# The first attention layer of a two-layer language model: from a loop over pairs of batches to unrolled pairs whose streams stand half a period apart

## The chip, the cores and the metric

The kernel runs on one core of a Trainium2 chip. Its time is the device time of one execution in microseconds, median of three runs: 3958.7 us (3956.8 to 3961.78). One more execution was profiled.

## The reference, cut to what matters

Eight sequences of 512 tokens with 256 features go through an embedding and two layers. The change is in the first attention. `hidden` is the layer norm of the embedded tokens; 16 heads of 16 features; seven overlapping windows of 128 tokens (stride 64); 64 convolved tokens and 64 learned ones as global keys.

```python
local = _sliding_window_attention(hidden_states)
glob = _compressed_global_attention(hidden_states, global_memory, conv_w, conv_b)
bcast = _information_broadcast(hidden_states)
gate = jax.nn.sigmoid(jnp.concatenate([local, glob], axis=-1) @ mix_w + mix_b)
mixed = gate * local + (1.0 - gate) * glob + bcast
return mixed @ out_w + out_b
```

The result is added to the embedded tokens; the sum (h1), its layer norm (x1) and four routing scores per token (s) are stored for the next part. `_information_broadcast` is linear and circular in the tokens, so it is a product with a circulant matrix.

## The kernel before

The program is embed, layer0_attention, local_attention, grouped_attention, experts (with layer 1 in it), one after another, each with its own buffers and semaphores. Only layer0_attention (L164) changes.

It loads twelve constants on the SP queue, waits for all of them, and then runs a hardware loop (`nc.Fori`) of four turns. Each turn is a block of its own on all engines and handles two batches, called streams, k = 0 and 1; a barrier stands between turns and the semaphores are cleared. Within a turn each engine's instructions for one stream are a Python generator that yields a stage number; `side_by_side` (L96) always issues the generator with the smallest stage next, so both streams go through the same stages in step. The order on each engine's queue is fixed by this, and an instruction that waits holds all behind it.

The stages of one batch:

- Load h (L310), layer norm on VectorE (L808, L371) into xp. ScalarE copies two token tiles (L518), TensorE turns them (L593), the convolution gives 64 global tokens (L601).
- DIFF: TensorE multiplies xp by the circulant matrix, tokens on partitions (L612), VectorE copies the result to bc (L417).
- GTURN, TURN: each number is split into three bf16 parts. Of each token tile j, SA is written by ScalarE (the high part, L537) and VectorE (L382 to L384), SB by GpSimd (the high part, L350, L351) and VectorE (the lower parts, L398, L401). TensorE turns both, half of the heads at a time (L642, L651), ScalarE copies to aT (L525), VectorE to bT (L389). TensorE multiplies with the global tokens (L632) and VectorE takes the maxima (L408). SHIFT: their negatives are split, turned (L661) and sent by three small DMAs into bT.
- UNIT: 11 units (seven windows, four global tiles), each in two halves of 8 heads: score products (L679, L681) into psA, one exponential on ScalarE over 1024 columns (L549), value products (L703) into psO; after two halves a copy (L444), a turning (L716), a reciprocal and a scaled copy (L451 to L457). Each stream has one psA of two banks, one psO and one psX, together all eight banks.
- GATES, for each of the four token tiles: turn local and global rows (L737), copy (L556), multiply by mix_w with tokens on partitions (L746), add the bias (L474), sigmoid (L564), mix (L477, L483 to L485), turn (L759), copy (L571), multiply by out_w (L768), add to h (L490, L491).
- SCORE: layer norm of h (L808, L574, L501), turn (L776), copy (L578), score product (L781), copy (L505), three stores.

## Time and profile before

| | |
|---|---|
| median of three runs | 3958.7 us |
| profiled execution, its own time | 3960.39 us |
| its span | 3958.7 us |
| TensorE busy | 3334.8 us (84%) |
| its weight loads | 2210.2 us (56%) |
| VectorE, ScalarE | 1788.1 us (45%), 1665.2 us (42%) |
| GpSimd | 359.8 us (9%) |
| mean granted TensorE clock | 0.926 |

Busy times are sums over the whole program; the weight loads overlap the products. The granted clock is a share of 2.4 GHz.

### The profile page before, as it was taken

The numbers are of one execution on the slowest core, as the hardware profiler recorded it, in microseconds if no ns is written. First come the engines' busy times: TensorE is split into PE (matmuls) and PEld (weight loads), VectorE is DVE, ScalarE is ACT, GpSimd is POOL, SyncE is SP. The second block draws the span as 40 slices with busy tenths as digits, with TensorE's granted clock in tenths as the row PEclk, the third lists the DMA queues.
The fourth block names the chain that finished last, engine by engine and source line by source line (L and its number), as shares of the span: only waits on it lengthen the run. The fifth ranks groups of instructions, "written<-read, shape, count | busy, mean of one in ns | idle before, by whom it ended". The sixth has DMA issues, their size and how long they took to land. (4 is left out here: it accounts for less than half of the span.)

```text
span 3958.7 us, 60135 instructions
## 1 busy us (share of the span) xinstructions
PE 3334.8 (84%) x22539; PEld 2210.2 (56%) x22539; DVE 1788.1 (45%) x5223; ACT 1665.2 (42%) x3914; POOL 359.8 (9%) x368
## 2 busy tenths in 40 slices
PE   2868768686999999998999999998799995997990
PEld 1646556573666666665565555565455453665660
DVE  3656556555666667763445444444234342000002
ACT  0534445353766676554455444454143331221210
POOL 3000000001112211210000000000001011000006
PEclk9888979798999999999999999999899997998995
DMA  6010000103222112113000000000101000212206
GB/s 222 9 44 2 31 21 20 31 11 105 50 54 52 50 50 53 48 40 117 27 4 25 27 27 25 20 9 21 61 27 33 11 17 16 101 55 78 88 11 180
DMA packets 150111, 185.26 MB, mean 47 GB/s; under 512 B 26993, under 2 KB 122524, under 8 KB 148800
## 3 DMA queue, kind: packets, MB, share of 16 engines
q1 hardware_dynamic: 142144, 166.48, 13.8%
q0 software_dynamic: 7680, 14.75, 1.4%
q8 instruction: 206, 3.38, 0.4%
q14 instruction: 81, 0.66, 0.1%
HBM read 92.27 MB, written 54.69 MB: 37 GB/s over the span
## 5 line engine op out<-in xcount | busy, mean ns | idle before, releaser
L1240 ACT ACTIVATE E<-sm,nm 128x256 f32<-128x256 f32 (+1 forms) x512 | 240.2, 472 | 246.7 <-DVE nm L1178 246.4
L1325 PE MATMUL psR<-zT,wqk 128*128 128x512 f32 x512 | 248.7, 610 | 1.1 <-ACTq L1221 1.1
L2640 DVE TENSOR_TENSOR eo<-psO,b 128x256 f32<-128x256 f32 x64 | 27.2, 425 | 492.3 <-PE psO L2610 492.3
L2629 ACT ACTIVATE hT<-psA,b 128x512 f32<-128x512 f32 x128 | 88.0, 687 | 332.5 <-PE psA L2599 332.5
L2599 PE MATMUL psA<-xT,w 128*128 128x512 f32 x512 | 226.6, 601 | 1.3 <-ACT xT L2621 1.3
L2610 PE MATMUL psO<-w,hT 128*128 128x256 f32 x1024 | 225.3, 381 | 1.6 <-ACT hT L2629 1.6
L2610 PEld LDWEIGHTS psO<-w,hT 128*128 128x128 f32 x1024 | 193.2, 190 | 30.9 <-ACT hT L2629 3.2
L549 ACT ACTIVATE E<-psA 128x1024 f32<-128x1024 f32 x176 | 179.9, 1024 | 62.0 <-PE psA L679 35.3
L2176 POOL DMA_INDIRECT disp_dram<-x,put x64 | 63.4, 991 | 1538.0 <-DVE put L2296 1520.9
L1178 DVE CUSTOM_DVE_ANT_0 sm<-psS,mask 128x256 f32<-128x256 f32 (+1 forms) x512 | 169.6, 387 | 65.3 <-PE psS L1342 42.7
L1534 PE MATMUL psR<-uT,wkv 128*128 128x384 f32 x512 | 194.6, 505 | 2.7 <-ACT wkv L1694 2.7
L1540 PE MATMUL psR<-wkv,uT 128*128 128x512 f32 x384 | 183.9, 603 | 0.0
L1894 PE MATMUL psS<-kT,qT 64*64 64x129 f32 (+2 forms) x1536 | 117.5, 408 | 66.4 <-issue 52.3
L2599 PEld LDWEIGHTS psA<-xT,w 128*128 128x128 f32 x512 | 98.7, 193 | 120.2 <-issue 117.3
L1861 ACT ACTIVATE E<-psS,nm 128x129 f32<-128x129 f32 (+1 forms) x256 | 104.5, 421 | 137.6 <-DVE nm L1806 137.5
L1342 PE MATMUL psS<-qk 64*128 64x256 f32 (+1 forms) x1024 | 132.8, 378 | 21.1 <-DMA qk<-rot 19.6
L1189 DVE TENSOR_TENSOR E<-E,rr 128x1024 f32<-128x1024 f32 (+1 forms) x128 | 139.8, 1092 | 4.4
L1125 POOL TENSOR_TENSOR rot<-prod 128x512 f32<-128x512 f32 x64 | 81.5, 1274 | 648.2 <-DVEq L1155 648.1
L1342 PEld LDWEIGHTS psS<-qk 64*128 64x128 f32 x1024 | 83.7, 188 | 93.1 <-issue 62.8
L1360 PEld LDWEIGHTS psO<-eT,v 128*64 128x64 f32 x1792 | 95.3, 136 | 70.5 <-issue 70.5
L1325 PEld LDWEIGHTS psR<-zT,wqk 128*128 128x128 f32 x512 | 88.2, 192 | 79.8 <-issue 75.0
L1833 DVE TENSOR_TENSOR E<-E,rr 128x258 f32<-128x258 f32 (+2 forms) x192 | 127.5, 692 | 4.4
(382 smaller groups left out, 6885.1 us busy)
## 6 DMA issues: line engine op xcount, KB each, us to landing
qk<-rot SPq DMA_DIRECT2D x512, 64.0 KB, 2.0
w<-ew_dram SPq DMA_DIRECT2D x16, 1024.0 KB, 8.9
h<-h_dram SPq DMA_DIRECT2D x24, 512.0 KB, 5.3
disp_dram<-blank SPq DMA_DIRECT2D x4, 2048.0 KB, 15.7
x<-x_dram SPq DMA_DIRECT2D x16, 512.0 KB, 4.3
xd<-disp_dram SPq DMA_DIRECT2D x8, 1024.0 KB, 5.4
eo_dram<-eo SPq DMA_DIRECT2D x8, 1024.0 KB, 6.6
h_dram<-h_emb SPq DMA_DIRECT2D x8, 512.0 KB, 5.8
```

Of the source, the lines that this page charges most:

```text
L549: nc.scalar.activation(EX[k][:, i % 2, :], psA[:, :, :].rearrange("p q n -> p (q n)"), ACT.Exp, scale=HD ** -0.5).then_inc(w.exp_done, 1)
L1178: last = nc.vector.tensor_tensor_reduce(sm[:, k, q, 2 * P - w:], psS[:, q % 2, c0 + 2 * P - w:c0 + 2 * P], mask[:, 2 * P - w:], 1.0, -NEG, ...
L1189: nc.vector.tensor_tensor(e, e, rr[:, k, :, None].to_broadcast([P, 4, w]), ALU.mult).then_inc(en_ready, 1)
L1240: last = nc.scalar.activation(E[:, k, q, 2 * P - w:], sm[:, k, q, 2 * P - w:], ACT.Exp, bias=nm[:, k, q:q + 1], scale=-1.0, accum_out=rs[: ...
L1325: last = nc.tensor.matmul(ps, w, zT[:, b % 2, c, :], start=(c == 0), stop=(c == 1))
L1342: last = nc.tensor.matmul(psS[:, q % 2, c0:c0 + w], qk[r, u % 2, 0, q // 2, P * n:P * n + P], qk[r, u % 2, 1, q // 2, k0:k0 + w], start=Tr ...
L1534: last = nc.tensor.matmul(ps[:, 0:CTX], wkv[:, g, c, P * hp:P * hp + P], uT[:, c, :], start=(c == 0), stop=(c == 1))
L1540: last = nc.tensor.matmul(ps, uT[:, c, P * t:P * t + P], wkv[:, g, c, INNER + 512 * n:INNER + 512 * n + 512], start=(c == 0), stop=(c == 1))
L1833: last = nc.vector.tensor_tensor(e, e, rr[:, k, 2 * i:2 * i + 2, None].to_broadcast([P, 2, n]), ALU.mult)
L1894: last = nc.tensor.matmul(psS[o, a, c0:c0 + n], qT[r, g, 2 * m + i, q0:q0 + NQ], kT[r, 2 * m + i, g, 0:n], start=True, stop=True, tile_pos ...
L2599: last = nc.tensor.matmul(psA[:, n % 4, :], w1[:, k % 2, c, P * n:P * n + P], xT[:, i % 2, c, :], start=(c == 0), stop=(c == 1))
L2610: last = nc.tensor.matmul(psO[:, q % 2, 0:C], hT[:, i % 2, n, P * t:P * t + P], w2[:, k % 2, n, :], start=(n == 0), stop=(n == HC - 1))
```

## The change

- The loop over pairs is unrolled into one block. `merge_turns` merges eight generators (four turns, two streams) on each engine. Its key is not the stage but a due time: `when` maps a stage to microseconds by a table, adds 160 per turn and 80 for stream 1. A generator of a later turn may thus be ahead of one of an earlier turn, and the second stream stands half a period behind. Semaphores are never cleared in the stage; waits count on from past turns (`Past`).
- h has two buffers per stream; the load of the next batch and its statistics stand inside the unit loop of the batch before.
- The loads of h are the first DMAs. The constants have two semaphores; TensorE first waits for five of them (identity, convolution, memory), the rest are waited for later.
- The copy of two token tiles goes to a buffer XN that holds all four, two by ScalarE, two by GpSimd. GpSimd also adds the output bias to h and writes the lower parts of SB.
- The gates have features on partitions: local and global rows are turned for all four tiles at once into psA, psO and psX, then products of 512 token columns, a sigmoid with the bias as a per-partition operand, and the circulant product with XN as weights, in the same layout, straight from PSUM into the sum. No turning of the mixed tile is needed ahead of out_w.
- The turning of the negated maxima moves behind the second half unit.

```diff
+def merge_turns(batch, when, turns):
+
+    running = {(turn, k): batch(k, turn) for turn in range(turns) for k in range(STREAMS)}
+    due = {(turn, k): (when(k, turn, next(running[turn, k])), turn, k) for turn, k in running}
+    while due:
+        turn, k = min(due, key=due.get)
+        try:
+            due[turn, k] = (when(k, turn, next(running[turn, k])), turn, k)
+        except StopIteration:
+            del due[turn, k]
...
+        CYCLE, LAG = 160, 80
+        DUE = ((CONV, 0), (TURN, 16), (UNIT, 60), (GATES, 115), (CONV + PERIOD, CYCLE))
+
+        def when(k, turn, stage):
+            lap = (stage - CONV) // PERIOD
+            at = stage - lap * PERIOD
+            for (x0, t0), (x1, t1) in zip(DUE, DUE[1:]):
+                if x0 <= at <= x1:
+                    return CYCLE * (turn + lap) + LAG * k + t0 + (at - x0) * (t1 - t0) / (x1 - x0)
...
+                def batch(k, turn):
+                    w, past, b = sig[k], Past(turn), turn * STREAMS + k
+                    if turn:
+                        yield UNIT + 5 - PERIOD
+                        if turn >= 2:
+                            sp.wait_ge(w.h_out, 16 * (turn - 1))
+                            sp.wait_ge(w.x1_ready, NT * (turn - 1))
+                        sp.dma_start(H[turn % 2][k][:, :, :], rows(d["h0"], b)).then_inc(w.h_in, 16)
...
+                    pool.wait_ge(w.xn_ready, past.xn_ready + NT)
+                    if turn:
+                        pool.wait_ge(w.bct_psum, past.bct_psum)
+                    nc.gpsimd.tensor_copy(XN[k][:, 2:NT, :].rearrange("p t (h d) -> p t h d", d=HD), xp[:, 2:NT, :, 0:HD]).then_inc(w.xn2_ready, 1)
+                    if turn == 0:
+                        pool.wait_ge(rest_in, REST_ALL)
+                    nc.gpsimd.tensor_tensor(h[:, :, :], h[:, :, :], outb[:, None, :].to_broadcast([P, NT, C]), ALU.add).then_inc(w.hb_ready, 1)
+                    for j in range(NT):
+                        yield TURN + 2 * j - 0.5
+                        x = xp[:, j, :, 0:HD]
+                        if turn or j:
+                            pool.wait_ge(w.tb_psum, past.tb_psum + 2 * j)
+                        nc.gpsimd.tensor_copy(sb[:, :, 0:4:3, :], x[:, :, None, :].to_broadcast([P, NH, 2, HD]))
+                        nc.gpsimd.tensor_copy(sb[:, :, 5, :], x)
+                        yield TURN + 2 * j - 0.2
+                        pool.wait_ge(w.sa_ready, past.sa_ready + j + 1)
+                        nc.gpsimd.tensor_copy(sb[:, :, 1:5:3, :], sa[:, :, 3, None, :].to_broadcast([P, NH, 2, HD]))
+                        nc.gpsimd.tensor_copy(sb[:, :, 2, :], sa[:, :, 5, :]).then_inc(w.sb_ready, 1)
...
+                    yield GATES + 0.3
+                    dve.wait_ge(w.pv_done, past.pv_done + NH2)
+                    dve.wait_ge(w.cat_psum, past.cat_psum + 2)
+                    nc.vector.tensor_copy(catT[:, 1, :], psA[:, 1, :]).then_inc(w.catd_ready, 1)
+                    yield GATES + 0.8
+                    dve.wait_ge(w.cat_psum, past.cat_psum + 4)
+                    nc.vector.tensor_copy(catT[:, 3, :], psX[:, :]).then_inc(w.catd_ready, 1)
+                    yield GATES + 1.5
+                    dve.wait_ge(w.cata_ready, past.cata_ready + 2)
+                    dve.wait_ge(w.catd_ready, past.catd_ready + 2)
+                    order.step(nc.vector.tensor_tensor(m[:, :, :], catT[:, 0:2, :], catT[:, 2:4, :], ALU.subtract))
+                    for c in range(2):
+                        yield GATES + 3.5 + c
+                        dve.wait_ge(w.z_psum, past.z_psum + 2)
+                        dve.wait_ge(w.gate_ready, past.gate_ready + c + 1)
+                        order.step(nc.vector.tensor_tensor(m[:, c, :], m[:, c, :], gate[:, c, :], ALU.mult))
+                        dve.wait_ge(w.bct_psum, past.bct_psum + c + 1)
+                        order.step(nc.vector.tensor_tensor(catT[:, 2 + c, :], (psO, psX)[c][:, :], catT[:, 2 + c, :], ALU.add))
+                        nc.vector.tensor_tensor(m[:, c, :], m[:, c, :], catT[:, 2 + c, :], ALU.add).then_inc(w.m_ready, 1)
+                    dve.wait_ge(w.hb_ready, past.hb_ready + 1)
+                    for c in range(2):
+                        yield GATES + 7.5 + c / 4
+                        dve.wait_ge(w.y_psum, past.y_psum + c + 1)
+                        nc.vector.tensor_tensor(h[:, 2 * c:2 * c + 2, :], h[:, 2 * c:2 * c + 2, :],
...
+                    yield GATES - 0.8
+                    act.wait_ge(w.pv_done, past.pv_done + NH2 - 1)
+                    act.wait_ge(w.cat_psum, past.cat_psum + 1)
+                    nc.scalar.copy(catT[:, 0, :], psA[:, 0, :]).then_inc(w.cata_ready, 1)
+                    yield GATES + 0.5
+                    act.wait_ge(w.pv_done, past.pv_done + NH2)
+                    act.wait_ge(w.cat_psum, past.cat_psum + 3)
+                    nc.scalar.copy(catT[:, 2, :], psO[:, :]).then_inc(w.cata_ready, 1)
+                    if turn == 0:
+                        act.wait_ge(rest_in, REST_ALL)
+                    for c in range(2):
+                        yield GATES + 2.5 + c
+                        act.wait_ge(w.z_psum, past.z_psum + c + 1)
+                        nc.scalar.activation(GATE[k][:, c, :], psA[:, c, :], ACT.Sigmoid, bias=mixb[:, c:c + 1]).then_inc(w.gate_ready, 1)
...
+                    for i in range(NH2 + 2):
+                        yield UNIT + i
+                        if i < NH2:
+                            scores(i)
+                        if 0 < i <= NH2:
+                            values(i - 1)
+                        if i == NH2:
+                            pe.wait_ge(w.local_ready, past.local_ready + 1)
+                            for q in range(2):
+                                concatenate(q)
+                        if i >= 3 and i % 2:
+                            turn_outputs((i - 3) // 2)
+                        if i == 1:
+                            pe.wait_ge(w.neg_ready, past.neg_ready + 1)
+                            for j in range(NT):
+                                last = nc.tensor.transpose(psXh[:, P * j:P * j + P], NG[k][:, j, :], identh[:, :])
+                            last.then_inc(w.ng_psum, 1)
+
+                    yield GATES
+                    pe.wait_ge(w.o_used, past.o_used + NU)
+                    for q in range(2, 4):
+                        concatenate(q)
+                    if turn == 0:
+                        pe.wait_ge(rest_in, REST_ALL)
+                    for c in range(2):
+                        yield GATES + 2 + c / 4
+                        pe.wait_ge(w.cata_ready, past.cata_ready + 2)
+                        pe.wait_ge(w.catd_ready, past.catd_ready + 2)
+                        for q in range(4):
+                            last = nc.tensor.matmul(psA[:, c, :], mixw[:, q, P * c:P * c + P], catT[:, q, :], start=(q == 0), stop=(q == 3))
+                        last.then_inc(w.z_psum, 1)
+                    for c in range(2):
+                        yield GATES + 3 + c
+                        pe.wait_ge(w.xc_ready, past.xc_ready + 1)
+                        pe.wait_ge(w.xn2_ready, past.xn2_ready + 1)
+                        for t in range(NT):
+                            last = nc.tensor.matmul((psO, psX)[c][:, :], xn[:, t, P * c:P * c + P],
+                                                    circ[:, (-t) % NT:(-t) % NT + NT, :].rearrange("p j n -> p (j n)"), start=(t == 0), stop=(t == NT - 1))
+                        last.then_inc(w.bct_psum, 1)
+                    yield GATES + 7
...
```

## Rows read from the trace of the kernel before

**Rows 1.** Windows, second pair: length, busy of PE, PEld, DVE, ACT, POOL; clock; DMA share; GB/s.

```profile
279.50:290.80 11.30, 0.01 (x1) 0.01 (x1) 5.08 (x22) 2.13 (x4) 0.00 (x0) 0.50 0.33 97
290.80:323.00 32.20, 27.75 (x138) 22.11 (x139) 9.26 (x22) 8.71 (x11) 1.99 (x4) 0.87 0.10 27
323.00:367.00 44.00, 30.98 (x388) 27.82 (x387) 41.42 (x78) 20.52 (x23) 6.53 (x12) 0.81 0.00 1
367.00:433.00 66.00, 64.03 (x1146) 49.33 (x1147) 34.38 (x80) 47.20 (x47) 0.00 (x0) 0.92 0.06 16
433.00:474.00 41.00, 31.04 (x142) 24.97 (x141) 21.70 (x56) 11.95 (x26) 0.00 (x0) 0.90 0.00 1
474.00:492.00 18.00, 10.01 (x31) 5.31 (x30) 9.34 (x32) 4.15 (x7) 0.00 (x0) 0.75 0.35 117
sum 212.50, PE 163.81 PEld 129.54 DVE 121.17 ACT 94.65 POOL 8.52; mean PE 27.30 PEld 21.59 DVE 20.20 ACT 15.78 POOL 1.42
```

**Rows 2.** Tile h1t: nanoseconds min/median/max, first and last start (us).

```profile
L310 SPq DMA_DIRECT2D h1t<-h_dram x8: 393/420/1444, 69.1 to 706.4; - x8
```

**Rows 3.** Timeline at the start: start us, us, engine, line [idle before].

```profile
54.28 0.36 SPq L273 DMA_DIRECT2D ident<-ident_dram  x1
...
68.34 0.23 DVE L291 CAST identh<-ident 128x128 bf16<-128x128 f32 x1 [6.44 <-DMA gp<-mem_dram]
...
69.12 0.99 SPq L310 DMA_DIRECT2D h1t<-h_dram  x2
...
78.03 1.11 PE L593 MATMUL psA<-ident,E 128*128 128x128 f32 x4 [78.03 <-ACT E L518]
```

**Rows 4.** Timeline between the pairs and at the end of the stage.

```profile
290.79 1.12 PE L593 MATMUL psA<-ident,E 128*128 128x128 f32 x4 [15.99 <-ACT E L518]
...
916.98 0.68 DVE L505 COPY E<-psO 4x512 f32<-4x512 f32 x1 [1.04 <-PE psO L781]
```

**Rows 5.** Groups of the second pair by line: busy us, mean ns, idle before.

```profile
L612 PE MATMUL psO<-xp,circ 128*128 128x256 f32 x64 | 14.3, 382 | 0.0
...
L474 DVE TENSOR_TENSOR E<-psA,mixb 128x256 f32<-128x256 f32 x8 | 3.4, 425 | 16.8 <-PE psA L746 13.5 <-issue 3.3
...
L417 DVE COPY bc<-psO 128x512 f32<-128x512 f32 x4 | 2.8, 692 | 10.0 <-PE psO L612 10.0
...
L398 DVE COPY sb<-sa 128x512 bf16<-128x512 bf16 x8 | 2.5, 311 | 0.0
L466 DVE TENSOR_TENSOR le<-le,ls 128x1024 f32<-128x1024 f32 x2 | 2.4, 1216 | 0.0
```

**Rows 6.** Groups on GpSimd: the second pair, then the whole program.

```profile
L350 POOL CAST sb<-xp 128x512 bf16<-128x512 f32 x8 | 5.0, 619 | 205.2 <-DVE xp L371 154.4 <-PE psO L651 50.8
...
L1125 POOL TENSOR_TENSOR rot<-prod 128x512 f32<-128x512 f32 x64 | 81.5, 1274 | 648.2 <-DVEq L1155 648.1
```

**Rows 7.** Timeline of the unit loop, 380 to 386 us.

```profile
380.84 0.66 PE L716 MATMUL psX<-ident,sa 128*128 128x128 f32 x4
...
381.33 0.61 PE L679 MATMUL psA<-bT,aT 96*128 96x128 bf16 x8
...
385.85 1.02 ACT L549 ACTIVATE E<-psA 128x1024 f32<-128x1024 f32 x1 [0.59 <-PE psA L679]
```

**Rows 8.** Timeline of the turning, and of the first exponential.

```profile
327.69 0.85 ACT L537 CAST sa<-xp 128x768 bf16<-128x768 f32 x1
...
328.44 1.02 ACT L525 COPY aT<-psX 96x1024 bf16<-96x1024 bf16 x1
328.58 0.57 DVE L382 TENSOR_TENSOR r<-xp,sa 128x256 f32<-128x256 f32 x1 [0.66 <-ACT sa L537]
...
331.00 0.41 DVE L382 TENSOR_TENSOR r<-xp,sa 128x256 f32<-128x256 f32 x1
...
368.51 1.28 ACT L549 ACT_TABLE_LOAD   x1
369.81 1.94 ACT L549 ACTIVATE E<-psA 128x1024 f32<-128x1024 f32 x2
```

918 lines of the change are left out of this document (426 added, 492 removed).

## The prediction

> **What bounds the kernel now.** I read the sums of the page first (TensorE 3334.8 us of a span of 3958.7, the others under half), then the loads of the hidden states, to find where the changed stage begins and ends, then one pair of batches in stretches, then groups of instructions and single instructions inside that pair. The eight loads start between 69.1 and 706.4 us, two per pair, so a pair takes (706.4 - 69.1) / 3 = 212.4 us [rows 2]. The last VectorE copy of the stage starts at 916.98 us [rows 4]; the next part of the kernel starts behind it. The stage is thus four pairs in a row, some 850 us of the span, and the change touches nothing else.
>
> In the second pair the reader should see that TensorE is the bound in one stretch only. In windows and global units it is busy 64.03 of 66 us; in the turning of tokens 30.98 of 44, where VectorE is busy 41.42; in the gates 31.04 of 41; in the scores behind them 10.01 of 18; and in the first 11.3 us of the pair not at all [rows 1]. Its first transpose waits for 15.99 us for the copy of normalised tokens, at 290.79 [rows 4]. The two streams are in step, so both are in the serial parts (turning, gates, layer norm) together and nothing fills them. The sum of all stretches is 163.81 us of TensorE in 212.5, 121.17 of VectorE, 94.65 of ScalarE, 8.52 of GpSimd [rows 1].
>
> Part of the 163.81 is a slow clock: the granted clock is 0.50 in the idle stretch, 0.75 to 0.92 in the others [rows 1]. Stretch by stretch, busy time times granted clock is 27.75 x 0.87 = 24.1, 30.98 x 0.81 = 25.1, 64.03 x 0.92 = 58.9, 31.04 x 0.90 = 27.9 and 10.01 x 0.75 = 7.5: 143.5 us of TensorE work per pair at the 2.4 GHz level.
>
> **What the change does to the work.** TensorE: the gate product keeps its columns and so does the circulant product (half as many instructions of 512 columns for the 64 of 256 of L612 [rows 5]); only weight loads get fewer. The 16 transposes of the mixed tile go; four like them take about 0.5 us [rows 7], so 2 us. Left: 141.5 us per pair.
>
> VectorE: the second half of SB goes to GpSimd (-2.5 for the wide copies; the narrow ones have half the elements, so between 1.3 and 2.5, and I take 1.7), the copies of the circulant product go (-2.8), seven groups of the size of L474 go (-7 x 3.4) [rows 5]. Per batch it gets two copies of 512 (2 x 0.69, as L417), one subtraction of 1024 (1.22, as L466), six operations of 512 (6 x 0.69) and two additions into h (2 x 0.69): 8.1 us, 16.2 per pair. 121.2 - 4.2 - 2.8 - 23.8 + 16.2 = 106.6 us.
>
> ScalarE: copies of the concatenated tile, 512 columns each, fall from eight to four (-2.4 at 0.6 each; VectorE's of this size takes 0.69 [rows 5]); the copies of the mixed tile turned go too, the sigmoids go from eight narrow to four wide ones; I count these two at -3. A table load takes 1.28 us [rows 8]. Before, a pair has four changes of table (root, exponential, sigmoid, root). In the new order the root and the sigmoids of one stream stand between the exponentials of the other: five changes per half period, ten per pair, +6 x 1.28 = +7.7. Sum about 97 us.
>
> The row shows that a load costs its own time and no more: it starts at 368.51, 0.01 us behind the copy before it, and the first exponential starts at 369.81 [rows 8]. The Trainium skill, ScalarE: Activation LUTs, section What ACT_TABLE_LOAD costs, adds about 1380 ns of drain to every switch, 2.66 us in all; by that the six loads would be 16 us and not 7.7, and ScalarE still below TensorE's sum, so the trace disagrees on the price and the time would hardly move.
>
> GpSimd: per tile four casts where two were. The wide one takes 0.619 [rows 6]; priced at that bound, the two new ones of 4 tiles and 2 streams are at most 8 x 2 x 0.62 = 10 us. The copy of two token tiles (512 elements) and h + outb (1024 elements) have no row of their own: between 0.62 and 1.27 for the first, and two times 1.27 from the addition of 512 elements for the second [rows 6], at most 2 x 3.8 = 7.6 per pair. 8.5 + 17 = about 26 us, far from a bound. What they add to the chain is latency: SB's low half comes about 1.1 us behind SA in place of 0.5, behind which TensorE's turning of SB and, in its queue, the turning of the second half of SA wait. I take 4 x 0.6 us per batch, within the chain below.
>
> **The period.** Two streams half a period apart share four engines, so the period of a pair P is at least TensorE's 141.5. One batch alone, from rows: a half unit is one product group (0.61, started 0.55 before the next group) and one exponential (1.02) [rows 7], as its score buffer is single: 1.65 with the hand-over, 22 of them 36 us. A tile of the turning is one ScalarE cast (0.85), three VectorE steps (about 1.3 together, from 0.41 to 0.57 each), and twice a turning and a copy of 1.01 [rows 8]: 5.2 us with the turnings, 6 with waits and GpSimd's share, 27 for four tiles with the last maxima. Convolution and the turned global tokens: half of 24.1 less half of 14 for the circulant, 5 us of TensorE, and about 8 of copies in between: 13. Gates, norm and scores with the circulant: (27.9 + 7.5 + 14 - 2) / 2 = 24 of TensorE and about 10 of ScalarE and VectorE pieces between them: 34. Sum 110 us. No stream's own chain is a bound then; TensorE is, with 71 us of work in each half period.
>
> It won't be reached. The order on each queue is fixed by due times, and an instruction that waits holds all behind it. The blocks that stand in the other stream's unit loop are the convolution (3.5 us of TensorE), a gate or circulant product (3.4 each), the layer norm of h on VectorE (1.8), two table loads (2.6). The loop has slack against them: 2.5 us per half by the plan of the due times (55 / 22) for 1.65 alone, 19 us in all. I allow 12 us per period for the misses. The clock: TensorE's share would be 0.87, as in the stretch with clock 0.87 and well under the 0.97 with clock 0.92 [rows 1], but its gaps are short and without the idle 16 us that precede the slow start; I take 0.93. P = 141.5 / 0.93 + 12 = 164 us (bounds: 142 and 212, the present one).
>
> **Head and tail.** Now the loads of h wait for all weights and start at 69.12; TensorE starts at 78.03 [rows 3]. In the new kernel they are the first issues, at about 54.3, and TensorE waits for six loads of weights (with twelve loads the waiting cast starts at 68.34, 14 us behind the first issue, of which I take some 0.45 per issue and the last landing; with seven issues before the last one needed, 12 us): start at 66. From there stream 0 runs alone until its local 80 of 160: 13 + 27 + 13 of the unit loop = 53 us. Then both run until stream 0 is done, 576 / 160 = 3.6 periods. Then stream 1 has 19 of 55 of its unit loop and all from the gates on: 12 + 34 = 46. The end is at 66 + 53 + 46 + 3.6 P = 165 + 3.6 P = 755 us for P = 164. Before it is 917 [rows 4]. Gain 162 us. In the profiled execution, 3960.4 us: 3798; it lies 1.7 over the median of the runs, 3958.7, so I forecast 3797 us. Its own range, P from 152 to 178, is 3754 to 3848.
>
> **Rivals.**
> (1) TensorE is met almost exactly, P = 145: end 687, time 3729. For it: in the unit loop two streams keep it busy 64.03 of 66 us. Against it: there each of them had the same loop, here one is in serial chains.
> (2) The waits of one stream in the fixed queues undo most of the overlap and only the bubble between pairs goes: 212.4 less the 26 us from the last score products to the first transpose, P = 186: end 835, time 3877. For it: 16 us idle before 290.79 is the only idle time that unrolling removes by itself.
> (3) GpSimd's added 17 us of work per pair hold VectorE. The rows bear out a little of it: a step of the split takes 0.57 us beside a GpSimd cast and 0.41 without [rows 8]. That is some 0.2 us lost per 1 us, 3.5 per pair, in the 12. If all 17 fell on the chain of the turning, P = 181, end 817, time 3859. The Trainium skill, SBUF — State Buffer, section SBUF: two separate sides, calls the pair of ports that both engines use an exclusive lock for the whole instruction; by this rule a VectorE operation with two SBUF inputs waits out the GpSimd one. The row agrees in sign, with 0.16 us and not a whole cast of 0.6.
> (4) Slower: convoy. The unit loop hands over between TensorE and ScalarE 22 times, and if at every such point the queue stands behind an instruction of the other stream that is not yet ready, the two chains add instead of overlapping. Half a period is then 110 and some 9 for the table loads and the blocks, P = 238: end 1022, time 4064. It decides from 165 + 3.6 P > 917, P over 209, about today's period. Against it: both have slack in the due times.
>
> **How the numbers follow.** Chances: forecast 0.55, (1) 0.15, (2) 0.15, (3) 0.07, (4) 0.08. The range 3725 to 3900 holds nearly all of the forecast and of (3), more than half of (1), and (2) up to P = 192; outside are about 0.06 + 0.05 + 0.08. Within 0.2% (8 us, about what this kernel's measurement can tell from no change) is P from 207 to 211: 0.02, from the upper end of (2). Faster 0.90, slower 0.08.
>
> **What would show it.** Loads of h stop being two together and the last DVE copy of the stage starts at 740 to 780. TensorE's start at 64 to 68 shows the head. The distance of the first exponentials of one stream from turn to turn is P. TensorE busy over 0.85 of the middle of the stage at clock 0.9 or more: the forecast; if it is busy under 0.75 of it with ScalarE's exponentials waiting on products that wait for VectorE of the other stream, it is (2) or (4). GpSimd rows over 0.9 us, or VectorE splits mostly at 0.57, speak for (3). Ten table loads per pair, 40 in all. The forecast is wrong if P is under 150 or over 180, even if the time falls in the range.

## The result: 3886.6 us, and the profile after

The changed kernel takes 3886.57 us (median of four runs, 3882.48 to 3895.61) against 3957.75 for the kernel before in the same session (3953.96 to 3961.78): a ratio of 0.9823, with an interval of 0.9803 to 0.9843. The gain is 71 us. The forecast was 162. The direction holds and the time lies in the range of 3725 to 3900, but only because that range took in most of the rivals: less than half of the gain came.

The changed stage first. These are the loads of the hidden states and the first transpose, from the timeline of the kernel after (start us, us, engine, line, operation, idle time before it and what ended it); they answer to [rows 3]:

```profile
52.79 0.92 SPq L314 DMA_DIRECT2D h1t<-h_dram  x2
53.76 0.50 SPq L318 DMA_DIRECT2D ident<-ident_dram  x1
...
65.03 1.12 PE L658 MATMUL psA<-ident,xn 128*128 128x128 f32 x4 [65.03 <-DMA gp<-mem_dram]
```

And its end, with the first load of the next part, where [rows 4] had the last VectorE copy at 916.98:

```profile
846.87 0.68 DVE L562 COPY E<-psX 4x512 f32<-4x512 f32 x1 [6.11 <-PE psX L838]
847.58 0.27 SPq L360 DMA_DIRECT2D s_dram<-E  x1
850.39 0.39 SPq L1119 DMA_DIRECT2D x<-x_dram  x1
```

TensorE starts 13 us earlier, as planned, and the stage ends 70 us earlier. So all of the gain lies in the stage, and all that is missing too: by the forecast this copy would start at 755.

The period is read from an event that occurs once per batch: the issue of the DMAs that lay the turned negated maxima into the product operand, two half units into the unit loop of a stream. From the queue of SyncE, after:

```profile
302.15 1.81 SPq L346 DMA_DIRECT2D bT<-ngT  x3
...
394.43 1.81 SPq L346 DMA_DIRECT2D bT<-ngT  x3
...
487.63 1.81 SPq L346 DMA_DIRECT2D bT<-ngT  x3
```

The outer two belong to stream 0, the middle one to stream 1: half a period is 92 us and P = 185.5 us (over the three distances of each stream, 185 to 188, with a mean of 185.3 for stream 0). Forecast: 164, from 152 to 178. One period in the view by stretches (start and end, length, busy time of PE, PEld, DVE, ACT, POOL with instructions, granted TensorE clock, DMA share, GB/s), which answers to the sum in [rows 1]:

```profile
302.20:487.40 185.20, 150.58 (x1761) 106.52 (x1754) 113.25 (x233) 94.39 (x106) 21.09 (x36) 0.95 0.09 28
```

TensorE is busy 150.58 us, where the forecast had 141.5 / 0.93 = 152.2. It is idle 34.6 us (31 to 33 in three other periods), where the forecast allowed 12. Every engine's work is about what was forecast; what is wrong is the one number of the sum that was an allowance and not a row. What TensorE waits for in this period is told by its view of waits (line and tile that wait, engine and line waited for; us in total, times, longest):

```profile
PE psX L703 <- DVE sa L443: 11.2, 6, 2.5
PE psA L734 <- ACT E L613: 6.6, 10, 1.1
PE psX L679 <- ACT gT L586: 3.1, 2, 1.5
PE psX L771 <- DVE sa L494: 2.9, 2, 1.4
PE psX L796 <- DVE ng L487: 2.1, 2, 1.0
```

The first line is the turning of a token tile, which waits for VectorE's split of that tile, while the other stream is in its unit loop. The second is the unit loop of a stream that has no other loop beside it: its next product group waits until the exponential has read the one score buffer, psA. What the first of them does to the other stream stands in the timeline, after, 429 to 437 us. Stream 1, whose event stands at 394.43 above, is in its unit loop here (L736 products, L613 exponentials); stream 0, whose next event comes at 487.63, turns its tiles (L600 cast, L441 to L443 split, L703 turning):

```profile
429.46 0.61 PE L736 MATMUL psA<-bT,gT 99*128 99x128 bf16 x8
...
430.57 1.02 ACT L613 ACTIVATE E<-psA 128x1024 f32<-128x1024 f32 x1
...
431.48 0.84 ACT L600 CAST sa<-xp 128x768 bf16<-128x768 f32 x1
432.36 0.42 DVE L441 TENSOR_TENSOR r<-xp,sa 128x256 f32<-128x256 f32 x1 [4.12 <-ACT sa L600]
432.81 0.43 DVE L442 CAST sa<-r 128x512 bf16<-128x512 f32 x1
433.27 0.42 DVE L443 TENSOR_TENSOR sa<-r,sa 128x256 bf16<-128x256 f32 x1
...
433.75 1.09 PE L703 MATMUL psX<-identh,sa 128*96 128x128 bf16 x8 [2.52 <-DVE sa L443]
...
435.65 1.06 PE L736 MATMUL psA<-bT,gT 99*128 99x128 bf16 x8
...
436.75 1.02 ACT L613 ACTIVATE E<-psA 128x1024 f32<-128x1024 f32 x1 [4.43 <-PE psA L736]
```

Read it as a ring. The cast of stream 0 is queued on ScalarE behind an exponential of stream 1. The split follows the cast. The turning waits 2.52 us for the split, and the products L736 of stream 1, whose score buffer is free once the exponential ends at 431.6, stand behind it in TensorE's queue. So ScalarE is idle for 4.43 us ahead of its next exponential, and the next cast of stream 0, at 443.88, stands behind that one and two more. From one exponential to the next it is 6.18 us here; the due times plan 2.5. The products also take 1.06 in place of 0.61 us behind the gap: the granted clock from 433.7 to 437 us is 0.50, the lower of the two levels. That the parts follow each other so is seen; how much of the 34.6 us this ring makes is not shown by this timeline. The cost on ScalarE's side shows in the page's costliest groups (busy us, mean ns | idle before, of which for the releaser named); first the kernel before, then after:

```profile
L549 ACT ACTIVATE E<-psA 128x1024 f32<-128x1024 f32 x176 | 179.9, 1024 | 62.0 <-PE psA L679 35.3
```

```profile
L613 ACT ACTIVATE E<-psA 128x1024 f32<-128x1024 f32 x176 | 180.2, 1024 | 241.0 <-PE psA L734 145.0
```

The same 176 exponentials of the same length wait four times as long for their products as before. With the two streams in step, the first experiment below, they wait 74.2 us.

### The profile page after: what moved, and what is told of

Its sections match the earlier page's. It is cut to its first block and busy times, and to the rows that moved or that the text cites. A ratio compares the mean times of both kernels' runs of the same rounds, so it can differ in the third digit from the quotient of the medians.

```text
span 3885.3 us, 59077 instructions
## 1 busy us (share of the span) xinstructions
PE 3324.0 (86%) x22219; PEld 2145.6 (55%) x22219; DVE 1752.7 (45%) x5007; ACT 1662.6 (43%) x3872; POOL 407.6 (10%) x448
## 5 line engine op out<-in xcount | busy, mean ns | idle before, releaser
L613 ACT ACTIVATE E<-psA 128x1024 f32<-128x1024 f32 x176 | 180.2, 1024 | 241.0 <-PE psA L734 145.0
L2666 PEld LDWEIGHTS psO<-w,hT 128*128 128x128 f32 x1024 | 193.4, 190 | 30.7 <-ACT hT L2685 3.2
```

The costliest lines, as they stand in the source:

```text
L613: nc.scalar.activation(EX[k][:, i % 2, :], psA[:, :, :].rearrange("p q n -> p (q n)"), ACT.Exp, scale=HD ** -0.5).then_inc(w.exp_done, 1)
L2666: last = nc.tensor.matmul(psO[:, q % 2, 0:C], hT[:, i % 2, n, P * t:P * t + P], w2[:, k % 2, n, :], start=(n == 0), stop=(n == HC - 1))
```

## The experiments

All runs below were made with runs of the kernel before beside them; ratios are to those, with 95% intervals.

**The two streams in step.** The same code and due times, with no lag between the streams:

```
-        CYCLE, LAG = 160, 80
+        CYCLE, LAG = 160, 0
```

> The changed kernel with LAG = 0 in place of 80: pairs still overlap each other and the gates are the new ones, but both streams go in step. Theory A (the half-period lag pays what it should, and the 184.6 us of a pair are what other costs leave): without it the unit loops of both streams fall together (60 us at TensorE's rate), the turnings together (VectorE-bound, 41 us), and a pair takes about 200 us; the stage ends near 900 us and the time is 3930 to 3950 us. Theory B (the lag gains little, since the fixed queues make it a loop that runs alone with holes in it; most of the 71 us came from the overlap of pairs and from the gates): a pair takes 178 to 188 us as well and the time is 3875 to 3895 us, as changed.

Measured: 3797.05 us (3795.02 to 3800.29), ratio 0.9605 (0.9588 to 0.9622). Neither expectation had this number (3930 to 3950, or 3875 to 3895). It is 90 us less than with the lag. The lag, which the forecast counted as the source of most of the gain, costs more than all that was gained. One period of this run (the same events at 304.46 and 476.75):

```profile
304.50:475.50 171.00, 150.45 (x1748) 110.10 (x1750) 113.08 (x232) 87.47 (x99) 23.62 (x36) 0.92 0.10 30
```

TensorE is busy for the same 150.4 us and idle for 20.5 in place of 34.6. ScalarE is busy 7 us less, as in step both streams take their roots and sigmoids together: four table loads in this period and not ten. Three stretches of 10 us from the unit loop of this run show why there is nothing to gain from the other half of the kernel there:

```profile
310.00:320.00 10.00, 10.00 (x191) 7.82 (x188) 5.68 (x14) 7.74 (x8) 0.00 (x0) 1.00 0.31 105
320.00:330.00 10.00, 10.00 (x201) 7.75 (x202) 6.43 (x16) 7.33 (x8) 0.00 (x0) 1.00 0.01 3
330.00:340.00 10.00, 10.00 (x200) 7.76 (x188) 5.75 (x16) 7.34 (x8) 0.00 (x0) 1.00 0.14 36
```

TensorE is busy 10.00 of 10 us at the full clock: there two unit loops fill each other without a gap. In the kernel with the lag, the stretch from 389.4 to 452.6 us, in which stream 1 has its unit loop, and the one behind it hold this:

```profile
389.40:452.60 63.20, 51.03 (x717) 38.27 (x715) 36.65 (x84) 35.27 (x40) 7.12 (x11) 0.95 0.11 34
452.60:482.60 30.00, 25.00 (x168) 15.84 (x165) 20.11 (x34) 12.12 (x15) 3.42 (x8) 0.94 0.06 14
```

12.2 of 63.2 us idle in the loop and 5.0 of 30 behind it, twice per period: 34. The stage that was the only full one before [rows 1] has got holes, and the serial parts have lost only some of theirs.

The last VectorE copy of the stage starts 90 us later than in step (846.87, and 756.74 there), and this can be laid out by the events above. Three periods: 3 x (185.3 - 170.9) = 43. The rest, 47, is fill and drain: the second stream has its last event 92.5 us later than the first; against it the first event comes 17 us earlier (116.5 against 133.9, with one stream running and not two) and what follows the last event is 28 us shorter (82 against 110).

**The same without any overlap of one pair with the next.** In step, and each pair ends before the next begins on every queue:

```
         def when(k, turn, stage):
+            return 10000 * turn + stage
...
-                    if turn + 1 < TURNS:
-                        dve.wait_ge(w.xn_ready, past.xn_ready + 2 * NT)
```

> The changed kernel with the stage itself as the key within a turn, streams in step, and no turn ahead of the one before it (the wait of the second norm for the next batch's tokens is taken out, as it would never end): only the unrolling, the new gates, the early loads and GpSimd's share are left. Both theories: the clearing and the barrier between pairs go and the loads are ahead (some 12 us per pair of the 16 idle before the first transpose), and the gates are some 8 us per pair shorter; a pair takes about 190 to 196 us, the time is 3900 to 3920 us. Theory A wants this at least 20 us above the changed kernel, theory B within 20 us of it.

Measured: 3858.61 us (3856.79 to 3861.45), ratio 0.9758 (0.9741 to 0.9774); events at 327.36 and 518.82, P = 191.5. It is 40 us under the lower end of what was expected. This takes the change apart, by where the stage ends (916.98 before, 820.89 here, 756.74 in step, 846.87 with the lag). Unrolled pairs, gates with features on partitions, early loads and the work moved to GpSimd, which no run tells apart: 96 us, which is about (212.4 - 191.5) = 21 for each of four pairs and 13 at the start. Overlap of the end of a pair with the start of the next, in step: 64 more, nearly all of it in three periods that are 21 us shorter each. The lag: 90 back. Between pairs TensorE still waits, though less than the 15.99 us of [rows 4]:

```profile
447.53 1.12 PE L657 MATMUL psA<-ident,xn 128*128 128x128 f32 x4 [9.90 <-ACT xn L578]
```

**No table for the root.** Both roots of the layer norms are computed with the exponential in their place, so the norms are scaled otherwise, and the root's table is never loaded:

```
-                    nc.scalar.activation(SD[k][:, :], MV[k][:, :, 1], ACT.Sqrt, ...)
+                    nc.scalar.activation(SD[k][:, :], MV[k][:, :, 1], ACT.Exp, ...)
```

> The changed kernel with Exp in place of Sqrt in both layer norms of the first attention, so that ScalarE changes tables only between exponential and sigmoid: the norms are then scaled otherwise, nothing else is left out. Six of the ten table loads of a pair go, 7.7 us of ScalarE. Theory C (table loads inside the other stream's unit loop hold the exponential and so the period): the two loads ahead of an exponential, 2.6 us per half period, come off, 7.3 half periods, 19 us less: about 3867 us. Theory B (the loop waits for TensorE behind long blocks anyway): 2 to 8 us less.

Measured: 3871.06 us (3868.66 to 3872.17), ratio 0.979 (0.9773 to 0.9807): 15.5 us less than with the root, though the intervals of the two ratios just touch. The profiled stage ends 15 us earlier too (832.00), and its period is 181.8 us, so 3.5 of the 14.4 us that the lag adds to each period come with these loads. Six loads of ten went per period, 7.7 us of ScalarE, over 3.6 periods 28 us; a little over half of that reached the end. ScalarE is busy only half of the time here, and its loads cost still, as some of them stand between two exponentials of the other stream. In the kernel after, both changes around a root:

```profile
412.35 1.28 ACT L635 ACT_TABLE_LOAD   x1
413.65 0.30 ACT L635 ACTIVATE sd<-mv,eps 128x4 f32<-128x4 f32 x1
413.96 1.28 ACT L613 ACT_TABLE_LOAD   x1
415.26 1.02 ACT L613 ACTIVATE E<-psA 128x1024 f32<-128x1024 f32 x1
```

A root of 0.30 us costs 2.9 us of ScalarE between two exponentials. The second load starts 0.01 us behind the root and the exponential 0.02 us behind the load, so a load costs its own 1.28 us, as [rows 8] had it.

**The output bias left out of h on GpSimd.** The addition of outb is not computed:

```
-                    nc.gpsimd.tensor_tensor(h[:, :, :], h[:, :, :], outb[...], ALU.add).then_inc(w.hb_ready, 1)
+                    pool.sem_inc(w.hb_ready, 1)
```

> The changed kernel without GpSimd's addition of the output bias to h (1024 columns, 2.35 us): the bias is left out of h. In the changed kernel VectorE's cast of 64 columns beside it takes 2.29 us where it takes 0.22 alone, and the cast before it 0.60. Theory D (GpSimd's work holds VectorE, and the unit loop starts late for it): 1 to 2.5 us off each half period, 7 to 18 us less, 3868 to 3879 us, and that cast is back at 0.22 us. Theory B: TensorE waits 1.04 us for it once per half period and fills it again later, so under 5 us less.

Measured: 3881.82 us (3875.95 to 3883.34), ratio 0.9815 (0.9796 to 0.9833); the medians differ by 5 us, the intervals of the ratios overlap, and so no gain is shown. GpSimd's addition is not the cause of the lost time. Yet it does something that the forecast set aside, below: without it VectorE's cast of the negated maxima, L486, takes 0.53 us in place of 2.29.

**A lag of 40 in place of 80.**

```
-        CYCLE, LAG = 160, 80
+        CYCLE, LAG = 160, 40
```

> The changed kernel with LAG = 40, between in step (3797 us) and the half period (3887 us). Lone-loop theory (two unit loops side by side fill each other's exponential, one alone has a cadence of 1.74 us per half unit with 1.2 to 1.4 us of TensorE work, and what the other stream puts in comes in lumps): the time goes with the share of the loop that runs alone; by the due times 40 of 55 us of it, for all of it at 80: about 3797 + 90 x 40 / 55 = 3860 us. Convoy theory (any difference of stage puts instructions that aren't ready ahead of ready ones): the full loss is there at 40 too, 3880 us or more.

Measured: 3915.86 us (3915.13 to 3917.76), ratio 0.9903 (0.9887 to 0.992), with P = 201.4: 29 us worse than a lag of 80. A theory in which the price is the time that a unit loop runs without the other stream's loop beside it falls with this: with 40, the loops stand beside each other for part of their length. The number is where the other expectation put it, by which any difference of stage costs (3880 us or more). One period of this run, and the waits of TensorE in it:

```profile
335.80:537.20 201.40, 160.69 (x1760) 115.11 (x1760) 110.81 (x233) 95.11 (x107) 22.77 (x36) 0.88 0.08 26
...
PE psX L703 <- DVE sa L443: 18.3, 8, 4.6
PE psA L734 <- ACT E L613: 5.1, 7, 2.2
PE psO L758 <- DVE sa L494: 4.9, 3, 3.6
```

The wait of the turning is 18.3 us, with the loop's products behind it. But of the 16 us by which this period is longer than with 80, TensorE is idle for only 6 (40.7 us for 34.6); the other 10 are busy time, at a granted clock of 0.88 for 0.95. By the due times, 40 of the 44 us of stream 1's turning stand in the loop of stream 0, where with 80 it is 19 us for each stream: in sum about the same, so why 40 is worse than 80 stays open.

**Due times as measured.** The stage limits of the plan set to what the trace shows (turning from 22, unit loop from 64, gates from 123):

```
-        DUE = ((CONV, 0), (TURN, 16), (UNIT, 60), (GATES, 115), (CONV + PERIOD, CYCLE))
+        DUE = ((CONV, 0), (TURN, 22), (UNIT, 64), (GATES, 123), (CONV + PERIOD, CYCLE))
```

> The changed kernel, lag 80, with the due times TURN 22, UNIT 64, GATES 123 in place of 16, 60, 115: the stages' measured distances scaled to a period of 160. Convoy theory in its mild form (the table is off, so the queues interleave wrongly): TensorE waits less for the split tokens, the period falls from 185 to 175 or less, time 3850 us or less. Lone-loop theory: the order changes little of it, 3875 to 3895 us.

Measured: 3913.7 us (3910.17 to 3919.46), ratio 0.9897 (0.988 to 0.9913), with distances of stream 0 from 186 to 198 us and a mean of 193. Neither expectation had this number. Times read from an execution that has the waits in it made a worse order than the first guess; the order matters by 27 us.

**The large blocks cut into small ones.** Convolution and output product are issued in four pieces each, so that at most some 1 us of either stands ahead of a product of the other stream's loop; VectorE's uses of them move with them:

```
                         for t in range(TAPS):
+                            if n and n % 2 == 0:
+                                yield CONV + 1.5 + 0.35 * n
...
                         for j in (2 * c, 2 * c + 1):
+                            if j:
+                                yield GATES + 6.2 + 0.45 * j
```

> The changed kernel, lag 80, with the convolution (8 products) and the output product (8 products) cut into four pieces each, spread over the other stream's unit loop, one per half unit or so, and VectorE's uses of them moved behind. Lone-loop theory: the pieces fill holes of 0.55 us that ScalarE's exponentials leave, 7 us of TensorE work per half period spread so; at most 8 x 0.55 = 4.4 us off each half period, 32 us in all, and at least 10: 3855 to 3877 us. Convoy theory: within 8 us of the changed kernel.

Measured: 3888.47 us (3876.12 to 3891.26), ratio 0.9824 (0.9806 to 0.9843): no change. The trace shows two effects that go against each other. The wait of L734's products (two lines lower here, as lines were added) falls from 6.6 to 2.4 us:

```profile
PE psX L705 <- DVE sa L443: 11.2, 6, 2.5
...
PE psA L736 <- ACT E L613: 2.4, 3, 1.1
```

But TensorE's busy time rises, in a stretch of the same length from 150.58 to 156.54 us, at a granted clock of 0.90 in place of 0.95:

```profile
302.20:487.40 185.20, 156.54 (x1708) 109.55 (x1706) 108.57 (x227) 91.54 (x103) 17.79 (x33) 0.90 0.09 28
```

Busy time times clock is 143.1 and 140.9 us, so the work is about the same. The period of this run is no shorter (184 to 191 us for stream 0, 187 in the mean), and a whole one, from 300.7 to 491.8 us, has 30.7 us idle and 160.4 busy at 0.89. So cutting the blocks took about 4 of the 34.6 us of idle time away and brought none of it as time. That the clock fell because the gaps were filled is not shown.

**In step, with the low half of SB on VectorE.** The two copies of the lower parts of each tile go back from GpSimd to VectorE:

```
-        CYCLE, LAG = 160, 80
+        CYCLE, LAG = 160, 0
...
-                        nc.gpsimd.tensor_copy(sb[:, :, 1:5:3, :], sa[:, :, 3, None, :]...)
-                        nc.gpsimd.tensor_copy(sb[:, :, 2, :], sa[:, :, 5, :])...
+                        nc.vector.tensor_copy(sb[:, :, 1:5:3, :], sa[:, :, 3, None, :]...)
+                        nc.vector.tensor_copy(sb[:, :, 2, :], sa[:, :, 5, :])...
```

> LAG = 0 as in e1, with the low parts of SB written by VectorE again as in the kernel before. Theory D (GpSimd's copies delay TensorE, which waits 0.25 to 0.72 us for them at each tile in e1): 8 x 0.5 = 4 us per pair less waiting, but VectorE, which bounds the turning, gets 4.2 us more per pair. I expect within 10 us of e1's 3797 us, 3787 to 3807; well under it would mean that the move to GpSimd was itself a loss.

Measured: 3796.55 us (3796.18 to 3797.54), ratio 0.9601 (0.9585 to 0.9617), the same as in step alone, as expected.

**A whole period of lag.** Stream 1 is then at the same stage as stream 0 in every turn, one batch behind, and the first and the last batch run alone:

```
-        CYCLE, LAG = 160, 80
+        CYCLE, LAG = 160, 160
```

> The changed kernel with LAG = 160, a whole period: the second stream's turn t stands beside the first stream's turn t + 1 at the same stages. If a lag as such or a loop that runs without its own pair costs, this is as slow as 3887 us. If what costs is that the streams are at different stages (convoy theory: instructions that aren't ready stand in the fixed queues ahead of the other stream's ready ones), the three inner periods are back at 171 us as in e1, and only a lone batch at each end is added: two lone batches of about 110 us each in place of one pair of 171, so 3797 + 49 = about 3846 us. The lone batch shows my figure of 110 us directly.

Measured: 3855.67 us (3853.71 to 3857.95), ratio 0.9755 (0.9739 to 0.9771), 31 us faster than a lag of 80 although it has the longest fill and drain of all, and within 10 us of the 3846 that were expected if only the difference of stage costs. Two of its inner periods:

```profile
251.40:421.30 169.90, 149.35 (x1762) 109.54 (x1761) 112.84 (x232) 88.79 (x100) 23.80 (x36) 0.93 0.10 30
421.30:594.40 173.10, 153.29 (x1777) 112.35 (x1778) 112.88 (x232) 88.90 (x102) 24.12 (x36) 0.92 0.10 30
```

They are 170 and 173 us, as in step. So what costs 14 us per period is not that one stream is late, but that the two are at different stages. The first batch alone also shows the forecast's lone chain at work. By its stages (start and convolution, turning, unit loop, gates and scores):

```profile
65.00:81.70 16.70, 7.97 (x37) 5.29 (x37) 3.26 (x8) 4.19 (x5) 3.87 (x5) 0.88 0.38 104
81.70:111.20 29.50, 22.04 (x193) 20.05 (x193) 18.89 (x26) 11.60 (x12) 6.72 (x14) 0.55 0.01 1
111.20:157.30 46.10, 38.10 (x572) 27.22 (x572) 20.59 (x59) 23.12 (x23) 0.00 (x0) 0.81 0.08 23
157.30:184.50 27.20, 21.86 (x72) 12.40 (x69) 16.22 (x24) 6.72 (x10) 8.14 (x8) 0.94 0.13 32
```

The sum is 119.5 us, where the forecast had 13 + 27 + 36 + 34 = 110. The largest difference is the unit loop, 46.1 us for 36: its half units take 1.74 us in the middle, where the granted clock is 1.00, and over 2.1 at its start, where it is about half of that. Two batches alone in a row would take 239 us; with a lag of 80 a pair takes 185, so 54 us of the two chains do overlap.

**The turning later in TensorE's queue.** With the lag of 80, the products that turn a tile are put 0.4 of a stage later, behind more of the other stream's loop, and so are the copies that read them:

```
-                        yield TURN + f
+                        yield TURN + f + 0.4
...
-                        yield TURN + f + 0.5
+                        yield TURN + f + 0.9
```

> The changed kernel, lag 80, with the turning's instructions on TensorE that wait for split tokens, and the copies behind them, 0.4 of a stage (1.8 us of due time) later, so that the other stream's unit loop stands ahead of them. Convoy theory: TensorE's waits for split tokens (11.2 us per period) fall to under 6, the period falls by 5 to 12 us and the time by 18 to 45, to 3842 to 3870 us. If instead each stream's own chain is what a period of 185 us consists of, the delay only lengthens it: 3887 to 3910 us.

Measured: 3902.66 us (3900.34 to 3905.1), ratio 0.9875 (0.9859 to 0.9892), P = 191. One period and its waits:

```profile
302.50:493.70 191.20, 158.90 (x1772) 114.55 (x1768) 113.61 (x233) 94.58 (x108) 21.13 (x36) 0.89 0.09 27
...
PE psO L777 <- DVE gl L511: 7.3, 2, 3.6
PE psX L703 <- DVE sa L443: 6.7, 4, 2.5
PE psA L734 <- ACT E L613: 6.6, 10, 1.1
```

The wait at which the edit was aimed falls from 11.2 to 6.7 us, and another of 7.3 takes its place, where the turning of the global rows ahead of the gates (L777) waits for VectorE. The kernel is 16 us slower, where the expectation by the waits in the queue was 18 to 45 us faster; the number lies where the other one put it (3887 to 3910), by which a stream's own chain makes the period. The wait that the view names first was therefore not by itself the price. Nor is idle time what was added: TensorE is idle 32.3 us here for 34.6, and busy 158.9 for 150.6, at a granted clock of 0.89 for 0.95. The longer period is busy time at the lower clock; why the clock is lower with this order is not shown.

**In step, with the bias addition and SB on VectorE.** Nothing is left out; GpSimd keeps only the copy of two token tiles and the two casts of SB's high part. The edit is that of the run in step with SB on VectorE, and this:

```
-                    nc.gpsimd.tensor_tensor(h[:, :, :], h[:, :, :], outb[...], ALU.add).then_inc(w.hb_ready, 1)
...
+                    nc.vector.tensor_tensor(h[:, :, :], h[:, :, :], outb[...], ALU.add).then_inc(w.hb_ready, 1)
                     yield GTURN + 1.2
```

> LAG = 0, SB's low parts on VectorE as in e8, and the addition of the output bias on VectorE behind the normalised tokens in place of GpSimd. VectorE gets 1.2 us per batch at a place where it waits for the convolution; GpSimd's 2.35 us no longer hold it. From e4 (5 us for all of it at lag 80) I expect 0 to 8 us below e8's 3797: 3789 to 3797 us.

Measured: 3800.96 us (3796.92 to 3807.34), ratio 0.9615 (0.9599 to 0.9631): 4 us over the upper end of what was expected and not told from in step alone.

**A lag of 8.** Enough that the streams' serial steps alternate, too little for the loops to part:

```
-        CYCLE, LAG = 160, 80
+        CYCLE, LAG = 160, 8
```

> The changed kernel with LAG = 8, some three half units of the unit loop. By the decomposition of e1 against the changed kernel a lag costs twice: once for filling and emptying (at 80 the stage ends 47 us later for it, so about 5 us at 8), and once per period where the streams stand at different stages (14.5 us per period at 80). If the second part comes with any difference of stage, the time is 3797 + 5 + 40, about 3840 us or more; if it needs the unit loop beside the other serial parts, the two loops still overlap in 47 of 55 us and it is 3800 to 3815 us.

Measured: 3810.96 us (3803.61 to 3811.46), ratio 0.9634 (0.9617 to 0.965), 14 us more than in step and within the second of the two expectations (3800 to 3815). Its period is 170.4 to 171 us, no shorter. Its profiled stage ends 10 us later than in step (766.96), which is fill and drain; the other 4 us lie behind the stage, where nothing was changed. So not every difference of stage costs: at 8, with the loops still side by side, a period costs nothing more. The fixed order in step had already interleaved the streams' serial steps as well as this shift does.

Over the lags 0, 8, 40, 80 and 160 the time is 3797, 3811, 3916, 3887 and 3856 us. Of these the version in step is the best; moving work back to VectorE made it no better. It beats the kernel before by 155 us and the changed one by 90.

## Why the prediction missed

**What bounds the kernel.** Right. Four pairs in a row with idle serial parts; TensorE's idle time per pair went from 48.6 us (212.4 less 163.8) to 20.5 with the pairs overlapped in step.

**Work per engine.** Right. TensorE busy 150.6 (152.2 forecast), ScalarE 94.4 (97), GpSimd 21.1 (26). VectorE has 113.25 where I had 106.6; some 4 us of the 6.6 is one operation that waits on GpSimd, twice per period (below). Table loads are ten per pair at 1.28 us, as forecast. Two readings were off without moving the sum much: four transposes take 0.66 us in [rows 7] and not 0.5, and the 0.87 called TensorE's share is its work over the period; busy for 152.2 of 164 us it would have been 0.93.

**Head.** The start is right: TensorE starts at 65.03 for 66. The batch that then runs alone is slower than its sum: its chain takes 119.5 us for 110, and not evenly. Convolution and turning take 16.7 and 29.5 us for 13 and 27, and so the first event comes at 116.5 us, 6.5 later than 66 + 13 + 27 + 4. The unit loop takes 46.1 for 36, gates and scores 27.2 for 34. In the turning of the first batch alone the granted clock was 0.55, between gaps (the row that starts at 81.70 above), while I had priced the products by rows at the higher level. The constant of the sum comes out at 847 - 3.6 x 185.3 = 180, for 165.

**The period.** Wrong, and this is the step that failed: "I allow 12 us per period for the misses." It is 34.6 us, and P is 185.3, over the 180 above which the forecast called itself wrong whatever the time. TensorE is busy for 0.81 of the period at a clock of 0.95, between the forecast's sign (over 0.85) and that of rivals 2 and 4 (under 0.75). 3.6 x (185.3 - 164) = 77 of the 92 us by which the stage ends late lie in this term, 15 in the constant. My reason for 12 was slack: 2.5 us per half by the plan of the due times for 1.65 that it needs alone. Alone it needs 1.74 at the full clock, as the first batch with a lag of 160 shows, and more at the lower one. And the slack of the plan is no slack of the queue. An instruction of the turning that waits holds the loop for as long as it waits, and the loop's delay holds the next cast of the turning on ScalarE, as in the timeline from 429 to 437 us; the loop spent 63 us where the plan gave 55. The same allowance would have been too small in step, where 20.5 us are idle: of the 22.6 us that are missing, 8.5 are there without a lag and 14 come with it.

**What was never priced.** The forecast set half a period of lag against the kernel before, and not against the same unrolled kernel in step. I had the rows for it: TensorE busy 64.03 of 66 us in the unit loop [rows 1] says that two loops in step fill each other, so only the serial parts had anything to give, and the overlap of one pair's end with the next one's start gives that without a lag. "Against it: there each of them had the same loop" stands even in rival 1, and was used there against P = 145 only. The fill and drain of the lag, 47 us more than in step, were in my 165 but never held against anything.

**The rivals.** Rival 2 (waits undo most of the overlap, P = 186, 3877 us) is nearest in period and time, and its sign was the trace's: exponentials that wait for products that wait for VectorE of the other stream. Its story is right only in part. By it the bubble between pairs alone would have gone; but the kernel of pairs one behind the other shows that the rest of the change gives 96 us without overlap, overlap in step 64 more, and the lag takes 90 back. Its end, 835, took the constant 165. Rival 4's ring is seen in the trace, but locally, with P = 185 and not 238. Rival 1 is excluded. For rival 3 as a cause nothing speaks: with the lag, leaving GpSimd's addition out changed the median by 5 us, within the intervals, and TensorE waits only 1.5 us per period for GpSimd's copies of SB; moving these copies to VectorE was run in step alone, and changed nothing.

**The lock that I set aside.** The change's longest GpSimd operation holds VectorE for its whole length. Timeline of the kernel after:

```profile
482.75 0.22 DVE L484 CAST ng<-mx 128x64 bf16<-128x64 f32 x1
...
483.50 2.35 POOL L378 TENSOR_TENSOR h1t<-h1t,outb 128x1024 f32<-128x1024 f32 x1
483.64 2.29 DVE L486 CAST ng<-nr 128x64 bf16<-128x64 f32 x1
```

The same cast of 64 columns takes 0.22 us at 482.75 and 2.29 beside GpSimd's addition, and ends 0.08 us behind it. The kernel in step has it with an operation of two SBUF inputs of 512 columns:

```profile
395.61 2.34 POOL L378 TENSOR_TENSOR h1t<-h1t,outb 128x1024 f32<-128x1024 f32 x1
395.74 2.77 DVE L540 TENSOR_TENSOR gl<-gl,E 128x512 f32<-128x512 f32 x1
```

The addition L540 takes 2.77 us and not the 0.69 that it takes at 481.92 in the kernel after. I had read 0.57 beside a cast against 0.41 [rows 8] as all that there was. The Trainium skill, SBUF — State Buffer, section SBUF: two separate sides, has the pair of ports that the two engines share as a lock, held for the whole instruction by whichever starts first, against a VectorE operation with two SBUF inputs or in a mode that takes both ports. By that rule the second case is what one should see, and the trace agrees with it and not with my reading. The cast has one input; the rows show its wait, and not in which mode it ran. In time it matters little here: about 2.1 us of VectorE twice per pair.

**What stays open.** That the different stages of the streams cost 14 us of each period is shown (in step and lags of 8 and 160 against 80), 3.5 of them go with the root's table loads, and the ring is seen in the trace. How much of the rest is the fixed order on the queues, and how much would remain with any order because each stream's own chain grows, is not: moving the turning later, new due times and small blocks each moved the waits and did not lower the period. Part of what they cost is TensorE's clock, 0.89 to 0.91 in the second period of stream 0 for 0.95 in the changed kernel; what brings it down is open too.

## What to carry to other kernels

Before staggering two streams, look at the stretch in which they do the same thing: if TensorE is full there, a lag takes from it, and here the serial parts gained more from the next pair's start, brought forward, with the streams in step. A lag over in-order queues was paid in three ways here: in fill and drain (47 us), in function tables that change more often (about 15), and in instructions that wait at the head of a queue with the other stream's work behind them, whose share is not measured by itself. And price the same change without its most daring part as a case of its own; here that case took 3797 us, by coincidence the very number forecast for the whole.

## What the hardware showed that was not expected

- GpSimd's 2.35 us addition held a VectorE cast of 0.22 us for 2.29 us and an operation of 0.69 us for 2.77.
- Cutting blocks took idle time of TensorE away and brought no time: in stretches of equal length the granted clock was 0.90 for 0.95 and busy time 156.5 us for 150.6. With the turning later, TensorE was idle 32.3 us per period for 34.6 and the period 6 us longer, at 0.89. In step the clock was 0.92, and 1.00 in the 30 us of the unit loop shown.
- Six table loads less per pair, 7.7 us of an engine that is busy half of the time, gave 15.5 us over 3.6 pairs.
